# A two-layer decoder on eight cores: LayerNorm sums on ScalarE, key masks on GpSimd, eight buffers for the hidden activations

## The chip, the cores and the metric

One Trainium2 chip, all 8 of its cores. Each core runs the same program on 16 of the 128 sequences. The time is that of the slowest core in microseconds (us). A change of more than 0.5% can be told from none.

## The reference

`x` is 128 sequences of 64 tokens of 128 features. Six layers are added or applied in turn, each to `_layernorm(x)`; two of them also read `ctx_1024`. Cut to what matters:

```
def _layernorm(x, axis=-1, eps=1e-05):
    m = jnp.mean(x, axis=axis, keepdims=True)
    v = jnp.var(x, axis=axis, keepdims=True)
    return (x - m) / jnp.sqrt(v + eps)

x = x + linear_attention(_layernorm(x))            # "la": rope, relu, 16 heads
x = x + mlstm(_layernorm(x), ctx, ctx)             # "ml": 8 heads, gates, running maxima, own norm
x = x + silu_experts(_layernorm(x))                # "r0" routes, "se": 8 experts top 2 and 2 shared
x = x + self_attention(_layernorm(x))              # "at", first half: 16 heads of 8, causal, rope
x = x + cross_attention(_layernorm(x), ctx, ctx)   # "at", second half
x = x + linear_experts(_layernorm(x))              # "r1" routes, "le": 20 experts, top 2
```

In this chain the layers `self_attention` and `linear_experts` have details (their own residual, biases, a GELU gate) that the change does not touch.

## The kernel before

A core holds its 1,024 tokens as 8 tiles of 128 tokens (`g.x`), worked on in 4 groups of 2 tiles (`TG = 2`), numbered 0 to 3 (0 to 7 in `at`, where 4 to 7 are the cross attention). Nothing of `x` leaves the chip between the layers. Weights come in five packs by DMA at the start.

The order of all work is written out by hand in the table `STEPS`: for each layer, engine and kind of step it has one tick per group (or per unit). Every engine walks through the ticks and issues, at each one, the steps that are due; within an engine the instructions then run strictly in this order. Engines are tied together only by semaphores: a step that waits blocks all that is behind it on its engine. A step is named here by layer, kind and group, as `ml.roots2`. `zeros` says how many matmuls of zeros (`Idle.work`, L295) TensorE does ahead of a step.

The mLSTM's LayerNorm, ahead of its queries, goes through these steps for each group: on VectorE `ml.stats` (two `bn_stats` L341 and two `bn_aggr` L344), on ScalarE `ml.roots` (an Ln L353 and an Exp L357 that give 1/sqrt), on GpSimd `ml.shifts` (L386, one instruction per tile: -mean times 1/sqrt), on ScalarE `ml.norm` (L729, one activation per tile with scale and bias), on TensorE `ml.q_turn` (a transpose), on ScalarE `ml.q_copy` (L734). The gates follow: `ml.gates` on TensorE (L811, L814), `ml.logs` on ScalarE (L718 to L722), `ml.scans` on VectorE (L886 to L906), `ml.args` on GpSimd, `ml.scores` on TensorE (L758 to L771), `ml.exp` on ScalarE (L709), `ml.weigh` on VectorE (L857), and `ml.last`, which has a LayerNorm of its own whose roots are `ml.last_roots`.

The key masks are in `at`: for each group, `km` holds the keys four times, each time with three of every four heads set to zero. ScalarE makes members 0 and 1 (L1411), GpSimd members 2 and 3 (L1336), and `at.scores` (L1459) waits for both.

The hidden activations are in `se`: VectorE writes `hid[:, n % HB, :]` (L1230) for 8 units in each group, from L1175's matmul and L1154's SiLU. Units 0 to 5 are then weighed into `hw` (L1237); units 6 and 7 are read by the down projection (L1208) itself. A buffer can be written again when its reader is done (L1228). Unit 7 has 64 rows only; the other 64 rows of its buffer meet zeros in the weights.

Of the kernel before, what the change touches and what calls it, by code (L numbers as in the profile page):

```python
# [6 lines left out]
ALU = mybir.AluOpType  # L7
# [4 lines left out]
P = 128  # L12
# [25 lines left out]
            "final": (12, 20, 30, 39),  # L38
            "out": (7, 13, 21, 26),
            "sums": (6, 11, 18, 23),  # L40
            "roots": (0, 2, 3, 10),
            "norm": (1, 4, 8, 14),
            "rope": (5, 9, 15, 24),
# [7 lines left out]
            "add": (12, 17, 25, 29),  # L51
            "weigh": (9, 14, 18, 23),
# [3 lines left out]
            "out": (8, 11, 16, 20),  # L56
# [5 lines left out]
            "values": (31, 32, 40, 41, 46, 47, 53, 54),  # L62
# [6 lines left out]
            "floor_exp": (35, 44, 51, 62),  # L69
            "exp": (33, 42, 50, 58),  # L70
            "logs": (25, 36, 46, 54),
            "q_copy": (22, 34, 43, 52),
            "k_copy": (16, 32, 37, 47),
            "roots": (17, 28, 38, 45),
            "last_roots": (41, 49, 57, -1),
            "norm": (19, 31, 40, 48),
# [4 lines left out]
            "masks": (10, 15, 21, 25),  # L81
            "values": (14, 16, 18, 23),
# [4 lines left out]
            "weigh": (24, 32, 37, 43),  # L87
            "last": (28, 34, 40, 47),
            "add": (31, 36, 41, 52),
            "stats": (13, 19, 27, 30),  # L90
            "scans": (21, 26, 33, 39),
# [4 lines left out]
            "turn": (48, 50, 55, 72),  # L96
# [3 lines left out]
            "copy": (56, 59, 63, 76),  # L100
            "exp": (61, 82),
            "roots": (53, 55, 60, -1),
# [7 lines left out]
            "weights": (46, 75),  # L110
            "stats": (35, 38, 42, 55),
            "best": (44, 68),
            "second": (45, 70),
# [9 lines left out]
            "copy": (216, 225, 229, 240),  # L123
            "exp": (230, 239, 244),
            "roots": (205, 219, 227, 236),
            "gelu": (226, 231, 242),
            "norm": (206, 220, 228, 237),
# [6 lines left out]
            "weights": (198, 209, 216),  # L134
            "stats": (184, 190, 194, 204),
            "best": (196, 200, 212),
            "second": (197, 207, 213),
# [4 lines left out]
            "up": (56, 57, 58, 60, 61, 62, 65, 68, 70, 73, 80, 83, 86, 88, 93, 94, 99, 100, 104, 106, 108, 115, 116, 118, 125, 129, 130, 135, 139, 140, 141, 149),  # L142
            "parts": (59, 76, 95, 120),
            "weight": (63, 64, 69, 71, 77, 78, 87, 91, 92, 96, 101, 103, 107, 109, 111, 121, 124, 126, 138, 142, 145, 146, 150, 153),
            "down": (66, 67, 74, 75, 81, 82, 84, 85, 90, 97, 98, 102, 105, 110, 112, 113, 119, 122, 123, 127, 128, 131, 132, 134, 143, 148, 151, 152, 157, 158, 159, 164),
# [3 lines left out]
            "casts": (27, 29, 70),  # L149
            "out": (83, 95, 106, 119),  # L150
            "silu": (64, 65, 66, 69, 71, 72, 73, 74, 75, 78, 79, 81, 84, 85, 86, 89, 90, 91, 92, 93, 96, 97, 98, 99, 101, 102, 103, 107, 108, 109, 112, 113),
            "part": (67, 77, 87, 100),
            "rest": (68, 80, 88, 104),
        },
        "dve": {
            "add": (77, 97, 111, 135),
            "hidden": (48, 49, 50, 54, 58, 59, 61, 63, 66, 67, 72, 74, 76, 80, 81, 85, 89, 90, 93, 94, 96, 100, 101, 104, 106, 109, 113, 117, 118, 121, 124, 125),
            "weigh": (56, 57, 60, 62, 64, 65, 73, 78, 79, 82, 86, 87, 92, 95, 99, 102, 103, 108, 116, 120, 122, 123, 126, 127),
            "rest": (51, 69, 83, 105),
            "part": (53, 71, 88, 112),  # L160
# [8 lines left out]
            "turn": (165, 169, 174, 176, 180, 185, 188, 190, 197, 201, 203, 208, 213, 216, 220, 223, 226, 230, 235, 237, 242, 245, 248, 251, 254, 257, 259, 261, 263, 266, 268, 272),  # L169
# [7 lines left out]
            "masks": (154, 155, 161, 162, 170, 171, 177, 178, 182, 186, 191, 192, 198, 200, 209, 211),  # L177
        },
        "act": {
            "final": (146, 155, 167, 178, 199, 214, 223, 234),  # L180
            "values": (115, 124, 138, 153, 164, 179, 190, 211),
            "qk": (-1, -1, -1, -1, 161, 175, 187, 195),
            "exp": (117, 118, 121, 128, 131, 132, 135, 140, 141, 142, 148, 151, 154, 156, 162, 166, 171, 172, 180, 181, 184, 185, 191, 196, 201, 202, 203, 208, 209, 213, 217, 222),
            "turn": (120, 123, 129, 130, 133, 137, 139, 143, 147, 149, 152, 157, 160, 165, 168, 169, 174, 177, 183, 186, 192, 194, 197, 200, 204, 207, 210, 212, 215, 218, 221, 224),
            "rows": (105, 111, 126, 136, 158, 170, 182, 193),
            "masks": (114, 122, 134, 145, 163, 176, 188, 198),
            "roots": (-1, -1, 116, 125, 150, 159, 173, 189),
            "base": (94, 110, 127, 144, -1, -1, -1, -1),
# [9 lines left out]
            "casts": (22,),  # L198
            "bias": (107,),
            "add": (151, 157, 165, 171, 183, 189, 193, 202),  # L200
            "rotate_q": (114, 130, 140, 147, -1, -1, -1, -1),
            "weigh": (144, 153, 161, 168, 178, 186, 192, 195),
            "max": (128, 129, 133, 134, 137, 138, 142, 143, 145, 146, 149, 150, 155, 156, 159, 160, 163, 164, 169, 170, 173, 174, 175, 176, 179, 180, 181, 182, 185, 187, 188, 191),
            "rotate_rest": (115, 132, 141, 148, -1, -1, -1, -1),
            "norm": (91, 110, 131, 139, 154, 162, 167, 177),
            "stats": (84, 98, 119, 136, 152, 158, 166, 172),
# [10 lines left out]
            "parts": (238, 245, 248, 250),  # L217
            "products": (232, 233, 235, 241, 243, 246, 247, 249),
        },
        "dve": {  # L220
            "products": (199, 201, 203, 205, 206, 208, 211, 214, 215, 218, 219, 221),
            "add": (210, 217, 220, 222),
# [21 lines left out]
        "at_rows": (1, 0, 2, 0, 1, 0, 1, 0),  # L244
        "at_weigh": (0, 0, 0, 0, 0, 3, 0, 1),
# [66 lines left out]
class LayerNorm:  # L312
# [6 lines left out]
    def __init__(self, g, name, tiles, by_pool=(), twice=False, by_act=False):  # L319
        self.eps, self.tables, self.by_pool, self.twice = g.ln_eps, g.tables, by_pool, twice  # L320
        self.roots_of = 2 if twice else 1
        if by_pool:
            self.v, self.halves = (g.sb(f"{name}_{k}", [P, self.roots_of, TG]) for k in ("shifted", "halves"))
            self.halves_set = g.sem(name + "_halves_set")
        self.st = g.sb(name + "_st", [P, tiles, 6])
        self.mv = g.sb(name + "_mv", [P, tiles, 2])
        self.log = g.sb(name + "_log", [P, self.roots_of, tiles])
        self.rstd = g.sb(name + "_rstd", [P, self.roots_of, tiles])
        self.step, self.root_step = g.sem(name + "_step"), g.sem(name + "_root_step")
        if by_act:  # L330
            self.shift, self.shifted = g.sb(name + "_shift", [P, tiles]), g.sem(name + "_shifted")
        self.seen = self.rooted = 0
# [13 lines left out]

    def roots(self, act, first):
# [5 lines left out]
        act.activation(self.log[:, 0, q], self.mv[:, q, 1], ACT.Ln, bias=self.eps[:, 0:1]).then_inc(self.root_step, 1)  # L353
# [28 lines left out]
    def shifts(self, pool, first, call):  # L382

        pool.wait_ge(self.root_step, self.steps_before(call + 1))
        for n in range(first, first + TG):
# [209 lines left out]
def mlstm(g, x_ready):  # L595
# [28 lines left out]
    ln, ln_h = LayerNorm(g, "ml_ln", g.tiles, by_act=True), LayerNorm(g, "ml_lnh", TG, by_pool=[N - 1])  # L624
# [72 lines left out]
    def act(act, t):  # L697
# [25 lines left out]
        for j in due(on_act["norm"], t):  # L723
# [128 lines left out]
    def dve(dve, t):  # L852
# [239 lines left out]
def silu_experts(g, router, x_ready):  # L1092
# [4 lines left out]
    HB = 4  # L1097
# [30 lines left out]
    def setup_pool(pool):  # L1128
        pool.memset(rw[:, :, :], 0.0).then_inc(cleared, 1)
        pool.memset(sel[:, :, :], 0.0).then_inc(cleared, 1)  # L1130
        pool.wait_ge(cleared, 2)

# [32 lines left out]
    def pe(pe, t):  # L1165
# [32 lines left out]
        for n in due(on_pe["down"], t):  # L1198
# [4 lines left out]
            else:  # L1203
                pe.wait_ge(hid_done, n + 1)
# [44 lines left out]
def softmax_attentions(g, x_ready):  # L1249
# [75 lines left out]
    def pool(pool, t):  # L1325
# [5 lines left out]
        for j in due(on_pool["masks"], t):  # L1331
# [3 lines left out]
            for m in range(M // 2, M):  # L1335
# [28 lines left out]
    def act(act, t):  # L1364
# [41 lines left out]
        for j in due(on_act["masks"], t):  # L1406
# [13 lines left out]
    def pe(pe, t):  # L1420
# [23 lines left out]
        for k in due(on_pe["scores"], t):  # L1444
            j = k // PPG
            u = j % 2
            if k % PPG == 0:
                pe.wait_ge(km_done, j + 1)
                pe.wait_ge(mask_done, M // 2 * (j + 1))
# [550 lines left out]
```

## Time and profile before

| | |
|---|---|
| time, median of 3 runs | 247.35 us (247.24 to 248.4) |
| the profiled execution | 247.07 us, of which 245.0 us are the span of its slowest core, core 2 |
| TensorE busy | 228.6 us, 93% of the span |
| VectorE busy | 187.9 us, 77% |
| ScalarE busy | 155.1 us, 63% |
| GpSimd busy | 76.4 us, 31% |

The span is the time from a core's first to its last instruction; the 2.07 us around it belong to the start and end of the program. "Busy" is the sum of the instructions' own times, so matmuls of zeros count as busy, and pipelined matmuls make TensorE look fuller than it is. In views of the profile, names of engines are PE (TensorE), DVE (VectorE), ACT (ScalarE), POOL (GpSimd).

### The profile page before, as it was taken

To read this page: it belongs to the slowest core of one execution; us is meant where nothing else is said; L and a number is where in the kernel's file an instruction comes from. 1 tells how busy PE (TensorE), PEld (TensorE's weight loads), DVE (VectorE), ACT (ScalarE), POOL (GpSimd) and SP (SyncE) were. 2 spreads that over 40 slices of the span, in tenths; PEclk is the share of its full clock that TensorE was granted. 3 is DMA by queue.
4 is the path that set the end of the run, shared out by engine and by line. 5 is a ranking of instruction groups with operands and counts; after the bars stand their busy time and mean duration, and the time that the engine had idled before them with its cause. 6 is when DMAs were issued, how large, how long until landed. Compare 5 with 4: busy or idle time off the path is not lost.

```text
span 245.0 us, 6137 instructions; the slowest of 8 cores (242.6 to 245.0 us)
## 1 busy us (share of the span) xinstructions
PE 228.6 (93%) x2199; PEld 157.4 (64%) x2199; DVE 187.9 (77%) x592; ACT 155.1 (63%) x404; POOL 76.4 (31%) x139
## 2 busy tenths in 40 slices
PE   8699988889999999999899998978999999999995
PEld 2356766666778777886676877856766734444455
DVE  2649879888968867588998887588767498999952
ACT  2336856543735633347889787789988783877630
POOL 8364455462140012150450413203100004262700
PEclk9889999999999999999999998999999999999999
DMA  6999300000000000000000000000000000000000
GB/s 157 303 328 329 116 0 4 3 3 1 3 0 0 3 1 1 0 0 3 0 3 4 0 4 3 0 3 3 0 3 5 0 0 3 0 0 23 21 24 21
DMA packets 2189, 8.41 MB, mean 34 GB/s; under 512 B 240, under 2 KB 1264, under 8 KB 1776
## 3 DMA queue, kind: packets, MB, share of 16 engines
q1 hardware_dynamic: 1872, 7.36, 9.4%
q10 hardware_dynamic: 288, 0.66, 1.1%
q8 instruction: 18, 0.29, 0.5%
q14 instruction: 11, 0.09, 0.1%
HBM read 7.50 MB, written 0.52 MB: 33 GB/s over the span
## 4 chain that ended last, share of the span: by engine, by line
PE 60%; DVE 16%; ACT 12%; issue 7%; DMA 2%; POOL 1%; SPq 0%; DVEq 0%; ACTq 0%; POOLq 0%
PE psum L1686 14%; PE psum L1175 6%; PE psum L1511 5%; PE psum L1434 4%; PE psum L1208 4%; PE psum L454 2%; DMA x<-in_x 2%; PE psum L1711 2%; ACT at_pT L1388 2%; ACT at_vB L1361 2%; PE psum L1527 2%; PE psum L1459 1%; DVE at_nm L1573 1%; PE psum L1491 1%; DVE se_hid L1230 1%
## 5 line engine op out<-in xcount | busy, mean ns | idle before, releaser
L1686 PE MATMUL psum<-pack_last,r_xT 128*128 128x512 f32 x80 | 37.3, 598 | 0.1
L1175 PE MATMUL psum<-r_xT,pack_late 128*128 128x256 f32 x120 | 30.4, 385 | 0.7 <-DVE se_hid L1230 0.5
L1573 DVE TENSOR_REDUCE at_nm<-psum 128x8 f32<-128x512 f32 x32 | 21.8, 682 | 7.2 <-PE psum L1459 7.0
L1730 DVE SCALAR_TENSOR_TENSOR le_acc<-psum,r_rw,le_acc 128x128 f32<-128x128 f32 x88 | 23.7, 343 | 2.6 <-issue 1.9
L1175 PEld LDWEIGHTS psum<-r_xT,pack_late 128*128 128x128 f32 x120 | 21.5, 190 | 5.4 <-DVE se_hid L1230 2.4
L1652 ACT ACTIVATE le_prod<-psum,r_rw 128x128 f32<-128x128 f32 x64 | 17.2, 373 | 11.4 <-PE psum L1686 11.4
L1577 DVE TENSOR_TENSOR at_prob<-psum,at_nm 128x512 f32<-128x512 f32 x32 | 22.1, 692 | 1.1
L1434 PE MATMUL psum<-pack_first,at_prob 128*128 128x128 f32 x128 | 20.7, 286 | 2.4 <-ACT at_pT L1388 2.0
L1686 PEld LDWEIGHTS psum<-pack_last,r_xT 128*128 128x128 f32 x80 | 13.9, 190 | 13.6 <-issue 11.3
L1388 ACT ACTIVATE at_pT<-psum 128x512 f32<-128x512 f32 x32 | 18.9, 592 | 4.8 <-PE psum L1434 4.4
L1383 ACT ACTIVATE at_prob<-at_prob 128x512 f32<-128x512 f32 x32 | 19.3, 627 | 1.6 <-DVE at_prob L1577 1.4
L1154 ACT ACTIVATE se_act_g<-psum 128x256 f32<-128x256 f32 x28 | 10.4, 381 | 14.3 <-PE psum L1175 8.2
L1434 PEld LDWEIGHTS psum<-pack_first,at_prob 128*128 128x128 f32 x128 | 14.7, 144 | 6.5 <-issue 4.2
L1511 PEld LDWEIGHTS psum<-at_vB,at_pT 128*64 128x64 f32 x512 | 16.1, 139 | 3.8 <-issue 2.8
L1511 PE MATMUL psum<-at_vB,at_pT 128*64 128x18 f32 x512 | 17.4, 213 | 0.0
L295 PE MATMUL psum<-idle_zeros 128*128 128x512 bf16 x49 | 15.5, 419 | 1.0 <-POOL idle_zeros L288 1.0
L1230 DVE TENSOR_TENSOR se_hid<-psum,se_act_g 128x256 f32<-128x256 f32 (+1 forms) x32 | 12.8, 417 | 4.1 <-ACT se_act_g L1154 1.8
L308 ACT ACT_TABLE_LOAD x11 | 14.1, 1283 | 1.8 <-POOL ln_eps L1861 1.6
L1336 POOL TENSOR_TENSOR at_km<-at_ra,pack_late 128x256 f32<-128x256 f32 x16 | 9.5, 612 | 17.2 <-ACT at_ra L1377 16.9
L1341 POOL TENSOR_TENSOR at_ra<-at_ra,at_rb 128x256 f32<-128x256 f32 x8 | 5.7, 730 | 25.8 <-DVE at_rb L1541 25.8
L1208 PE MATMUL psum<-se_hw,pack_late 128*128 128x256 f32 x48 | 13.4, 385 | 0.0
L1237 DVE TENSOR_TENSOR se_hw<-psum,se_hid 128x256 f32<-128x256 f32 x24 | 9.7, 419 | 4.0 <-PE psum L1196 3.3
(227 smaller groups left out, 488.4 us busy)
## 6 DMA issues: line engine op xcount, KB each, us to landing
pack_late<-in_late SPq DMA_DIRECT2D x1, 2796.0 KB, 18.9
pack_last<-in_last SPq DMA_DIRECT2D x1, 1420.5 KB, 24.5
ctx_rows<-in_ctx_rows SPq DMA_DIRECT2D x1, 1024.0 KB, 10.3
x<-in_x SPq DMA_DIRECT2D x4, 128.0 KB, 6.3
ctx_tokens<-in_ctx SPq DMA_DIRECT2D x1, 512.0 KB, 19.7
out<-x SPq DMA_DIRECT2D x4, 128.0 KB, 1.7
pack_mid<-in_mid SPq DMA_DIRECT2D x1, 409.0 KB, 7.3
pack_early<-in_early ACTq DMA_DIRECT2D x1, 392.0 KB, 6.5
```

What stands on the lines that cost most here:

```text
L295: pe.matmul(bank.ap, self.zeros[:, :], self.zeros[:, :].unsqueeze(1).to_broadcast([P, bank.ap.shape[-1] // P, P]), start=True, stop=True)
L1175: mm = pe.matmul(bank.ap[:, TOK * half:TOK * half + TOK], w1[:, half, unit, :], xT[:, TOK * k:TOK * k + TOK], start=True, stop=True)
L1208: mm = pe.matmul(out_ps, w2[:, unit, :], by_unit, start=(unit == 0), stop=(unit == UNITS - 1))
L1383: act.activation(p, p, ACT.Exp, scale=SCALE).then_inc(exp_done, 1)
L1388: act.activation(pT[:, k % 2, half, :], pT_b.ap, ACT.Copy).then_inc(pT_done, 1)
L1434: mm = pe.transpose(pT_b.ap[:, P * c:P * c + P], prob[:, k % 2, gr, P * pr:P * pr + P], g.ident[:, :])
L1511: mm = pe.matmul(o_ps[q, k % PPG, 2 * VW * n:2 * VW * n + 2 * VW], pT[:, k % 2, half, P * c + SEQ * i:P * c + SEQ * i + SEQ], vB[:, j % VB ...
L1573: dve.tensor_reduce(nm[:, k % 2, gs, :], scores(half), AX.X, ALU.max).then_inc(nm_done, 1)
L1577: dve.tensor_tensor(prob[:, k % 2, gs, :].rearrange("p g (m k) -> p g m k", m=M), scores(half), nm[:, k % 2, gs, :].unsqueeze(3).to_broadc ...
L1652: op = act.activation(prod[:, j % 2, q, i, d], act_bank(n, q).ap[:, d], ACT.Copy, scale=rw[:, TG * j + q, C * c + e:C * c + e + 1])
L1686: pe.matmul(bank.ap, xT[:, P * m:P * m + P], we[:, c, :], start=True, stop=True).then_inc(ready, 1)
L1730: dve.scalar_tensor_tensor(out=acc[:, j % 2, q, :], in0=dve_bank(n, q).ap[:, D * e:D * e + D], scalar=rw[:, TG * j + q, C * c + e:C * c + ...
```

## The change

There are three, and an order in `STEPS` made anew around them.

1. The statistics of the mLSTM's LayerNorm go from VectorE to ScalarE. `ml.stats` becomes `ml.sums`: for each of the two tiles an activation Identity with scale -1/D whose accumulated output is the negative mean, then for each an activation Square with that as bias, whose accumulated output is the sum of squared deviations. `ml.roots` reads that sum with a scale of 1/D. `ml.shifts` is one `tensor_tensor` for both tiles. Three casts that stood in `ml.stats0` stay on VectorE as `ml.casts0`.
2. Of the key masks ScalarE makes member 0 alone, GpSimd members 1 to 3.
3. `hid` has 8 buffers in place of 4; GpSimd sets the unused 64 rows of unit 7's buffer to zero once.

```
 class LayerNorm:
+    def sums(self, act, tiles):
+        if self.seen:
+            act.wait_ge(self.step, 2 * TG * self.seen)
+        for k, (n, rows) in enumerate(tiles):
+            act.activation(self.spare[:, 0, k, :], rows, ACT.Identity, scale=-1.0 / D, accum_out=self.negative[:, n:n + 1]).then_inc(self.step, 1)
+        for k, (n, rows) in enumerate(tiles):
+            act.wait_ge(self.step, 2 * TG * self.seen + k + 1)
+            act.activation(self.spare[:, 1, k, :], rows, ACT.Square, bias=self.negative[:, n:n + 1], accum_out=self.squares[:, n:n + 1]).then_inc(self.step, 1)
+        self.seen += 1
     def roots(self, act, first):
-        act.activation(self.log[:, 0, q], self.mv[:, q, 1], ACT.Ln, bias=self.eps[:, 0:1])
+        act.activation(self.log[:, 0, q], self.squares[:, q], ACT.Ln, bias=self.eps[:, 0:1], scale=1.0 / D)
     def shifts(self, pool, first, call):
+        pool.tensor_tensor(self.shift[:, q], self.negative[:, q], self.rstd[:, 0, q], ALU.mult)
 mlstm, act:
+        for j in due(on_act["sums"], t):
+            act.wait_ge(*x_ready(j))
+            ln.sums(act, group_rows(g, j))
 mlstm, dve:
-        for j in due(on_dve["stats"], t):
-            dve.wait_ge(*x_ready(j))
-            ln.statistics(dve, group_rows(g, j))
+        for j in due(on_dve["casts"], t):
 silu_experts:
-    HB = 4
+    HB = 8
+        pool.memset(hid[HALF:P, UNITS - 1, :], 0.0).then_inc(cleared, 1)
 softmax_attentions, pool:
-            for m in range(M // 2, M):
+            for m in range(1, M):
 softmax_attentions, act:
-            for m in range(M // 2):
-                op = act.activation(km[:, j % 2, :, m, :], by_row(ra[:, j % 2, 1, :]), ACT.Copy, scale=m_member[:, m:m + 1])
-            op.then_inc(km_done, 1)
+            act.activation(km[:, j % 2, :, 0, :], by_row(ra[:, j % 2, 1, :]), ACT.Copy, scale=m_member[:, 0:1]).then_inc(km_done, 1)
```

Where the ticks put the new steps in ScalarE's order (before, then after; unchanged parts left out):

```
... la.rope2  ml.k_copy0 ml.roots0          la.sums2 ml.norm0 la.final1 la.out2 ml.q_copy0 ...
... la.rope2  ml.sums0 ml.roots0 ml.k_copy0 la.sums2 ml.norm0 la.final1 la.out2 ml.q_copy0 ...
... ml.logs0          la.out3 se.casts0 ml.roots1 se.casts1 la.final2 ml.norm1 ml.k_copy1 ml.exp0 ...
... ml.logs0 ml.sums1 la.out3 se.casts0 ml.roots1 se.casts1 la.final2 ml.norm1 ml.k_copy1 ml.exp0 ...
... ml.k_copy2 ml.roots2 la.final3          ml.norm2 ml.last_roots0 ml.exp1          ml.q_copy2 ...
... ml.k_copy2 ml.sums2 la.final3 ml.roots2 ml.norm2 ml.last_roots0 ml.exp1 ml.sums3 ml.q_copy2 ...
```

VectorE's order is the same without the four `ml.stats`; on the other engines some ten neighbouring steps change places, nearly all in `se` and later. The matmuls of zeros go from 49 to 56: 4 more ahead of `la.final3` and 3 fewer ahead of `ml.floor_turn1`, 1 more ahead of `la.sums0`, 1 fewer ahead of `ml.scores3`, 1 more and 4 more ahead of `at.weigh2` and `at.weigh3`, 1 fewer each ahead of `at.weigh5` and `at.rows4`, 3 more ahead of `r1.turn3`.

## Rows read from the trace of the kernel before

**Rows 1.** The page: busy time by engine; matmuls of zeros (mean ns of one).
```profile
PE 228.6 (93%) x2199; PEld 157.4 (64%) x2199; DVE 187.9 (77%) x592; ACT 155.1 (63%) x404; POOL 76.4 (31%) x139
...
L295 PE MATMUL psum<-idle_zeros 128*128 128x512 bf16 x49 | 15.5, 419 | 1.0 <-POOL idle_zeros L288 1.0
```

**Rows 2.** Spans and granted clocks of two cores.
```profile
core 1: 244.4 us, clock 0.993
core 2: 245.0 us, clock 0.986
```

**Rows 3.** Stretches of 12 us: length, busy PE, PEld, DVE, ACT, POOL, then granted clock.
```profile
36.00:48.00 12.00, 10.98 (x206) 7.93 (x202) 10.75 (x47) 6.59 (x21) 6.94 (x16) 1.00 0.02 3
...
84.00:96.00 12.00, 11.88 (x62) 9.29 (x61) 8.19 (x29) 4.88 (x13) 2.28 (x6) 1.00 0.01 3
...
156.00:168.00 12.00, 10.54 (x161) 7.91 (x158) 9.65 (x21) 10.70 (x28) 3.06 (x5) 1.00 0.01 1
```

**Rows 4.** Groups by form: busy us, mean ns of one | idle before.
```profile
L1383 ACT ACTIVATE at_prob<-at_prob 128x512 f32<-128x512 f32 x32 | 19.3, 627 | 1.6 <-DVE at_prob L1577 1.4
...
L1411 ACT ACTIVATE at_km<-at_ra,pack_late 128x256 f32<-128x256 f32 x16 | 7.2, 502 | 0.8 <-POOL at_ra L1341 0.7
...
L729 ACT ACTIVATE ml_q_tok<-x,ml_ln_shift,ml_ln_rstd 128x128 f32<-128x128 f32 x8 | 3.5, 484 | 0.7 <-POOL ml_ln_shift L386 0.6
...
L386 POOL TENSOR_SCALAR ml_ln_shift<-ml_ln_mv,ml_ln_rstd 128x1 f32<-128x1 f32 x8 | 2.0, 265 | 6.9 <-ACT ml_ln_rstd L357 6.8
...
L357 ACT ACTIVATE ml_ln_rstd<-ml_ln_log 128x2 f32<-128x2 f32 x4 | 0.8, 204 | 0.1
```

**Rows 5.** ScalarE's timeline, groups 0 and 1: start, us, [idle before].
```profile
20.96 0.39 ACT L740 ACTIVATE ml_kT<-psum 128x256 f32<-128x256 f32 x1
21.48 0.29 ACT L353 ACTIVATE ml_ln_log<-ml_ln_mv,ln_eps 128x2 f32<-128x2 f32 x1
...
21.92 0.61 ACT L529 ACTIVATE la_qk<-la_ra 128x512 f32<-128x512 f32 x1
...
27.44 0.37 ACT L524 ACTIVATE la_qT<-psum 128x256 f32<-128x256 f32 x1
```

**Rows 6.** VectorE's timeline.
```profile
22.93 0.69 DVE L582 TENSOR_TENSOR la_ra<-psum,pack_early 128x512 f32<-128x512 f32 x1 [0.18 <-PE psum L454]
...
40.30 0.48 DVE L341 BATCH_NORM_STATS2 ml_ln_st<-x 128x6 f32<-128x128 f32 x2
...
40.92 0.58 DVE L866 SCALAR_TENSOR_TENSOR ml_hn<-ml_h,ml_lnh_mv,pack_mid 128x128 f32<-128x128 f32 x2
...
43.46 0.23 DVE L889 TENSOR_TENSOR ml_f_min<-ml_f_min,ml_f_abs 128x64 f32<-128x64 f32 x1
```

**Rows 7.** TensorE's timeline.
```profile
28.48 0.71 PE L502 MATMUL psum<-la_kvm,la_qT 128*64 128x144 f32 x8
...
41.80 0.32 PE L811 MATMUL psum<-ml_qT,pack_mid 128*32 128x64 f32 x8 [0.64 <-ACT ml_fl L703]
```

**Rows 8.** ScalarE's timeline, groups 2 and 3.
```profile
37.39 0.29 ACT L353 ACTIVATE ml_ln_log<-ml_ln_mv,ln_eps 128x2 f32<-128x2 f32 x1 [2.06 <-DVE ml_ln_mv L344]
...
40.12 1.00 ACT L709 ACTIVATE ml_dE<-psum 128x1024 f32<-128x1024 f32 x1
41.20 0.38 ACT L734 ACTIVATE ml_qT<-psum 128x256 f32<-128x256 f32 x1
```

**Rows 9.** VectorE's timeline in the silu experts.
```profile
90.95 0.86 DVE L1230 TENSOR_TENSOR se_hid<-psum,se_act_g 128x256 f32<-128x256 f32 x2 [1.60 <-PE psum L1208]
```

**Rows 10.** The chain that ended last, at a key mask.
```profile
118.74 0.80 ACT at_km L1411 x2
```

**Rows 11.** GpSimd's timeline at the masks of group 4.
```profile
147.61 1.18 POOL L1336 TENSOR_TENSOR at_km<-at_ra,pack_late 128x256 f32<-128x256 f32 x2 [5.98 <-ACT at_ra L1377]
```

**Rows 12.** TensorE's timeline behind the masks of group 4.
```profile
148.90 0.69 PE L1459 MATMUL psum<-at_km,at_ra 32*64 32x256 f32 x16 [0.28 <-ACT at_km L1411]
...
150.65 0.90 PE L1434 MATMUL psum<-pack_first,at_prob 128*128 128x128 f32 x4 [0.67 <-ACT at_pT L1388]
```

More of the change, by code:

```diff
@@ L68 @@
         "act": {
[L69 to L76, printed above, removed]
+            "floor_exp": (37, 48, 55, 65),
+            "exp": (35, 45, 54, 62),
+            "logs": (26, 38, 50, 58),
+            "q_copy": (23, 36, 47, 56),
+            "k_copy": (18, 34, 39, 51),
+            "roots": (17, 30, 42, 49),
+            "last_roots": (44, 53, 61, -1),
+            "norm": (20, 33, 43, 52),
+            "sums": (16, 27, 40, 46),
         },
@@ L86 @@
         "dve": {
[L87 to L91, printed above, removed]
+            "weigh": (23, 29, 34, 40),
+            "last": (26, 31, 37, 44),
+            "add": (28, 33, 38, 49),
+            "scans": (20, 25, 30, 36),
+            "casts": (13,),
         },
@@ L99 @@
         "act": {
-            "copy": (56, 59, 63, 76),
-            "exp": (61, 82),
-            "roots": (53, 55, 60, -1),
+            "copy": (60, 64, 67, 79),
+            "exp": (66, 86),
+            "roots": (57, 59, 63, -1),
         },
@@ L122 @@
         "act": {
[L123 to L127, printed above, removed]
+            "copy": (220, 229, 233, 242),
+            "exp": (234, 244, 249),
+            "roots": (209, 223, 231, 240),
+            "gelu": (230, 235, 246),
+            "norm": (210, 224, 232, 241),
         },
@@ L148 @@
         "act": {
[L149 to L153, printed above, removed]
+            "casts": (29, 31, 74),
+            "out": (87, 98, 110, 123),
+            "silu": (68, 69, 70, 72, 75, 76, 77, 78, 80, 81, 83, 85, 88, 89, 90, 93, 94, 95, 96, 99, 100, 101, 102, 103, 105, 106, 107, 111, 112, 113, 116, 117),
+            "part": (71, 82, 91, 104),
+            "rest": (73, 84, 92, 108),
         },
         "dve": {
[L156 to L160, printed above, removed]
+            "add": (74, 94, 108, 132),
+            "hidden": (45, 46, 48, 51, 55, 56, 58, 60, 63, 64, 69, 71, 73, 77, 78, 82, 86, 87, 90, 91, 93, 97, 98, 101, 103, 106, 110, 114, 115, 118, 121, 122),
+            "weigh": (53, 54, 57, 59, 61, 62, 70, 75, 76, 79, 83, 84, 89, 92, 96, 99, 100, 105, 113, 117, 119, 120, 123, 124),
+            "rest": (47, 66, 80, 102),
+            "part": (50, 68, 85, 109),
         },
@@ L331, in __init__ @@
             self.shift, self.shifted = g.sb(name + "_shift", [P, tiles]), g.sem(name + "_shifted")
+        self.sums_by_act = sums_by_act
+        if sums_by_act:
+            self.negative, self.squares = (g.sb(f"{name}_{k}", [P, tiles]) for k in ("negative", "squares"))
+            self.spare = g.sb(name + "_spare", [P, 2, TG, D])
         self.seen = self.rooted = 0
@@ L384, in shifts @@
         pool.wait_ge(self.root_step, self.steps_before(call + 1))
+        if self.sums_by_act:
+            q = slice(first, first + TG)
+            pool.tensor_tensor(self.shift[:, q], self.negative[:, q], self.rstd[:, 0, q], ALU.mult).then_inc(self.shifted, TG)
+            return
         for n in range(first, first + TG):
```

122 lines of the change are left out of this document (64 added, 58 removed).

## The prediction, as it was made

> **What bounds the kernel now.** I read the page first. There the reader is to see TensorE at 93%, VectorE at 77%, ScalarE at 63% [rows 1], and that such shares are averages over stages with different limits. So the stretches come next [rows 3]. In the silu experts TensorE is busy 11.88 of 12 us: no other engine can win anything there unless it is TensorE that gets less to do, and it does not. In the mLSTM VectorE has 10.75 of 12 us and ScalarE 6.59, TensorE 10.98 with small matmuls. In the attentions ScalarE has 10.70 and TensorE 10.54 of 12. So each part of the change falls into a stage with a limit of its own: the sums into the mLSTM, where VectorE is full; the buffers into the experts, where TensorE is; the masks into the attentions, where ScalarE is.
>
> Then I followed the steps in time, engine by engine, since the order on each engine is fixed and what counts is who stands behind a longer step. The rows without a bracket started with no idle time of their engine before them; a bracket says how long it sat idle and for whom. Two rows of the cores say what one stretch of low clock costs: core 2 has a mean clock of 0.986 against 0.993 on core 1, and a span only 0.6 us longer [rows 2].
>
> **What one call of the sums costs ScalarE (S).** The trace of before has no activation with an accumulated output, so S is bounded from rows. Without operands per partition, 2 elements take 204 ns and 512 take 627 ns [rows 4], 0.83 ns for each element, so 128 elements take about 0.31 us. With two such operands 128 elements take 0.484 us [rows 4], so with one about 0.40 us. Neighbours overlap a little (two masks of 0.502 us are 0.80 us of the chain [rows 4, 10]); I take 0.09 us for each. Low end: two Identity at 0.22, two Square at 0.31, and the last one's 0.09 of tail, 1.15 us, if the accumulated output is free. High end: each of the four has another small instruction behind it that reads the accumulator out, as short as the smallest activation here, 0.204 us [rows 4]: 1.95 us. I take the middle, 1.5, since nothing in the rows decides between them. What it takes off VectorE is read from the same group: bn_stats starts at 40.30 and the next work at 40.92 [rows 6], 0.62 us for each of four groups. On GpSimd one shift of 265 ns instead of two [rows 4] gives back about 0.2 us.
>
> The Trainium skill, ScalarE: Activation LUTs, section Rules for kernel authors, says to put adds and multiplies on VectorE and not on ScalarE. The rows point the same way for this size: 0.62 us there against 1.15 to 1.95 here. By that rule alone the move would be a loss; by the sum below it is one because of where the calls stand.
>
> **Where S stands in the mLSTM, step by step (S = 1.5).**
> 1. `ml.sums0` stands ahead of `ml.roots0`, `ml.k_copy0` and `la.sums2`. ScalarE is free at 20.96, had no idle time from there on, and `la.sums2` began at 21.92 [rows 5]. It now begins at 20.96 + 1.5 + 0.44 for the roots (21.48 to 21.92) + 0.3 for the copy and hand-over, about 23.2: S - 0.2, or 1.3 us late. `la.rope3` on VectorE needs it, and had 0.4 us to spare (21.92 + 0.61 = 22.53 against 22.93 [rows 5, 6]): about 0.9 late. All behind it, through GpSimd's rotation and TensorE to `ml.logs0`, is late by that: S - 0.6.
> 2. `ml.sums1` stands between `ml.logs0` and `la.out3`, where ScalarE had no idle time (27.44 [rows 5]). `la.out3` comes 0.9 + 1.5 = 2.4 late. TensorE waits for it at 28.48 [rows 7]; the copy was done at 27.81, so 0.67 is to spare: 1.75 late, 2S - 1.25. Behind this wait on TensorE are `ml.scores0`, the floor, `ml.q_turn1` and with them `ml.exp0` and `ml.weigh0`. VectorE's full stretch only begins behind them, so its 0.62 us saved so far buy nothing.
> 3. `ml.sums2` stands where ScalarE sat idle for 2.06 us waiting for VectorE's statistics (37.39 [rows 8]). It fits in there and costs nothing; this cover is gone from S = 2.06 on. VectorE's 0.62 us less and GpSimd's 0.2 take about 0.2 off up to `ml.exp1`: 1.55 late.
> 4. `ml.sums3` stands between `ml.exp1` and `ml.q_copy2`, again with no idle time (40.12 + 1.00, then 41.20 [rows 8]). `ml.q_copy2` is 1.55 + 1.5 = 3.05 late, less 0.1. TensorE already waited at `ml.gates2` (41.80, for the floor's Exp right behind the same copy [rows 7]), so the gates, `ml.logs2` and then `ml.scans2` on VectorE (L889 at 43.46 [rows 6]) are late by the whole of it: 3S - 1.55, or 2.95 us. Behind that scan VectorE has nearly no idle time up to the router, so nothing is taken back.
>
> The silu experts then start 2.95 us later, on a TensorE that is full. Bounds from S: 1.9 us and 4.3 us.
>
> **The hidden buffers.** They remove VectorE's wait of 1.60 us for a down projection (90.95 [rows 9]). That lies beside a TensorE that is busy 11.88 of 12 us [rows 3], so I cost it at nothing; if the cover were gone it would give those 1.60 us. The memset is in the setup, ahead of the first work. The few neighbours that change places in `se` are the same work: 0.
>
> **The key masks.** ScalarE loses one activation of 0.50 us [rows 4] in each of 8 groups, 4.0 us less overlap, about 3.4. GpSimd's pair takes 1.18 us [rows 11]; a third makes 1.77. What counts is where masks are on the path: at 118.74 both are in the chain with 0.80 us [rows 10], half of which is 0.4. In group 4 ScalarE gives 0.4, but GpSimd now ends at 147.61 + 1.77 = 149.38, where TensorE began the scores at 148.90 [rows 11, 12]: they are 0.5 late, and 0.67 of idle time behind them (at 150.65 [rows 12]) takes it up. So this group gives 0.2 or so, and the other six something where ScalarE is what TensorE waits for. ScalarE has 10.70 us of work in a stretch of 12 [rows 3], so I take a third of the 3.4 us: -1.2. Bounds: 0 (all of it becomes waiting for GpSimd) and -2.4.
>
> **Matmuls of zeros.** One has a mean of 419 ns on the page, with overlap [rows 1]. One more ahead of `la.sums0` stands in the first transposes' way: +0.2, bounds 0 and 0.4. The others stand where TensorE waits, or, as the 4 ahead of `at.weigh3`, cost some tenths and may spare the low clock behind them, 0.6 us by the two cores [rows 2]: 0.
>
> **Sum.** 247.07 (the profiled execution: 245.0 of span and 2.07 around it) + 2.95 - 1.2 + 0.2 + 0 = 249.0. The median of the runs is 0.28 above the profiled execution: 249.3 us.
>
> **The rivals.**
> - *VectorE's relief decides.* VectorE is full in the mLSTM [rows 3], the four calls leave it, and ScalarE had idle time of the size of S (2.06 us at 37.39 [rows 8]). If the four calls mostly fall into such gaps, three groups give 0.62 each and the masks their 1.2: 247.35 - 1.9 - 1.2 = 244.3. It decides from S of about 0.9 downwards, where 3S - 1.55 is no more than what the masks give back; or if the slacks in steps 1, 2 and 4 are each half a microsecond larger than I read them. For it: the full VectorE. Against it: three of the four calls stand where ScalarE had no gap. The Trainium skill, Perfetto Trace Analysis, section Identifying the Most-Contended Engine, says to optimise the engine with the highest occupancy first; of the two that is VectorE, 77% against 63%, and the trace agrees on the shares.
> - *It cancels.* The accumulated output is free (S = 1.15, steps 1 to 4 give 1.9) and the masks give their 2.4: 246.9 with the zeros' 0.2 within the half percent around no change, as is one call less on the path: 247.3.
> - *The clock falls in the new wait.* Between `ml.q_turn2` and `ml.gates2` TensorE sat idle 0.64 us [rows 7]; now it would be near 2.5 us. Should the granted clock go from 2.4 to 1.2 GHz behind it, that costs by the two cores 0.6 us, and more in a stage without slack, up to 1.7: 251.0.
> - *The masks do nothing*, as GpSimd's third comes too late each time: 249.3 + 1.2 = 250.5. I count it to the forecast's own range.
>
> **How the numbers follow.** Forecast with S from 1.15 to 1.95: 0.49, its own range 248.0 to 250.8. VectorE's relief: 0.21. It cancels: 0.20. The clock falls: 0.10. Faster by over 0.5% (below 246.1): 0.22, the relief and a part of the cancelling. Within 0.5%: 0.22. Slower (above 248.6): 0.56. The range from 245.6 to 251.4 leaves out most of the relief case above and the worst of the clock case, 2 in 10.
>
> **What would show it.** Right: four accumulating activations per group that take 1.15 to 1.95 us together on ScalarE; `la.out3` on TensorE (L502) at about 30.2 instead of 28.48; `ml.gates2` at about 44.8 instead of 41.80 after a wait for ScalarE; the experts' first up projection some 3 us later than before; the way from there to the last instruction about 1.2 us shorter; TensorE waiting for GpSimd at the scores of group 4. Wrong: S outside its bounds; gaps on VectorE around `ml.scans2` that stay under 1 us; a way through the experts that changes by more than half a microsecond; a time through the attentions that is unchanged.

## The result, and the profile after

The changed kernel takes 260.91 us in the median of 4 runs (259.8 to 261.86); the kernel before took 247.3 on the same chip. The ratio is 1.052, with a 95% interval of 1.046 to 1.058: slower, as forecast, but by 13.6 us and not by 2, and far above the range. (Executions in which a whole die was disturbed are left out of the ratios here and below, not always out of the medians; the ratios of experiments 2 and 3 rest on two executions each.) The profiled execution took 261.86 us, its slowest core 259.6.

The page of the changed kernel, the lines that answer to [rows 1]:
```profile
PE 239.8 (92%) x2206; PEld 162.9 (63%) x2206; DVE 187.1 (72%) x576; ACT 157.9 (61%) x428; POOL 80.1 (31%) x144
...
L296 PE MATMUL psum<-idle_zeros 128*128 128x512 bf16 x56 | 20.7, 482 | 1.0 <-POOL idle_zeros L289 1.0
```
TensorE is busy for 11 us more than before, and a matmul of zeros, which is the same work, takes 482 ns in the mean instead of 419. The change adds seven of these: at the page's 15.5 us for 49, in which overlaps count once, 2.2 of the 11 us. The next view, spans and clocks of three of the eight cores, answers to [rows 2]:
```profile
core 5: 248.0 us, clock 1.000
core 6: 259.6 us, clock 0.947
core 7: 257.7 us, clock 0.954
```
The span goes with the clock: the last core of the 4 runs took 257.6 to 259.6 us at clocks of 0.941 to 0.947, cores at 1.000 took 247.9 to 249.4. Which core falls changes: core 4 has 0.986 here and is the last one in the three other runs. So there are two questions: why a core whose clock never fell takes 248.0, and why the others fell. For the second, stretches of 12 us of core 6 (length, busy PE, PEld, DVE, ACT, POOL, then the granted clock), as in [rows 3]:
```profile
36.00:48.00 12.00, 9.51 (x166) 6.80 (x158) 7.27 (x23) 8.54 (x34) 4.33 (x10) 0.96 0.01 2
48.00:60.00 12.00, 11.08 (x166) 7.43 (x166) 7.34 (x30) 5.06 (x17) 4.21 (x9) 0.61 0.01 1
60.00:72.00 12.00, 12.00 (x104) 7.75 (x102) 6.86 (x24) 3.48 (x11) 4.05 (x7) 0.54 0.01 1
72.00:84.00 12.00, 11.36 (x87) 8.36 (x87) 10.11 (x43) 6.17 (x14) 2.67 (x6) 1.00 0.01 2
```
From about 51 to 71 us the granted clock is 0.50, which is 1.2 GHz, and TensorE looks busier for it: 12.00 of 12 us. VectorE, which had 10.75 us in the mLSTM before [rows 3], has 7.34 and 6.86. (Falls lie elsewhere too: on core 1 the clock is 0.76 and 0.53 in the stretches from 24 to 48 us.) TensorE's timeline of core 6 shows what came ahead of the fall and what it costs:
```profile
48.06 0.32 PE L837 MATMUL psum<-ml_qT,pack_mid 128*32 128x64 f32 x8 [1.73 <-ACT ml_fl L726]
...
51.27 1.99 PE L784 MATMUL psum<-ml_qT,ml_kE 32*128 32x64 f32 x32
```
The first is `ml.gates2` behind the wait that the prediction had seen coming; the second is a set of scores that takes 1.12 us at full clock. The Trainium skill, TensorE: Matmul & The Clock Gate, section HAM oscillation, describes a kernel in which TensorE waits for a transfer ahead of every tile and falls back to the lower clock each time. The trace agrees in kind only: here the wait is for ScalarE, it is one of 1.73 us, and about 20 us at half clock begin some 2.5 us behind it.

For the first question I read core 5 of the changed kernel against core 7 of the kernel before, both at 1.000 throughout. Positions count from the second projection of linear attention, since the cores start at slightly different times. TensorE's timeline of the kernel before, core 7:
```profile
11.49 1.53 PE L454 MATMUL psum<-pack_first,la_xnT 128*128 128x384 f32 x4 [1.74 <-ACT la_vo L543]
...
27.44 0.71 PE L502 MATMUL psum<-la_kvm,la_qT 128*64 128x144 f32 x8
...
40.76 0.32 PE L811 MATMUL psum<-ml_qT,pack_mid 128*32 128x64 f32 x8 [0.64 <-ACT ml_fl L703]
...
60.11 2.75 PE L1175 MATMUL psum<-r_xT,pack_late 128*128 128x256 f32 x12
```
and of the changed kernel, core 5:
```profile
10.95 1.53 PE L477 MATMUL psum<-pack_first,la_xnT 128*128 128x384 f32 x4 [1.74 <-ACT la_vo L566]
...
29.03 0.71 PE L525 MATMUL psum<-la_kvm,la_qT 128*64 128x144 f32 x8
...
39.65 1.04 PE L296 MATMUL psum<-idle_zeros 128*128 128x512 bf16 x4
...
43.57 0.32 PE L837 MATMUL psum<-ml_qT,pack_mid 128*32 128x64 f32 x8 [1.73 <-ACT ml_fl L726]
...
62.17 1.03 PE L1201 MATMUL psum<-r_xT,pack_late 128*128 128x256 f32 x4
...
159.75 1.03 PE L296 MATMUL psum<-idle_zeros 128*128 128x512 bf16 x4
...
216.13 0.81 PE L296 MATMUL psum<-idle_zeros 128*128 128x512 bf16 x3
```
`la.out3` is 18.08 behind the projection instead of 15.95, so 2.13 late (forecast 1.75); `ml.gates2` 32.62 instead of 29.27, so 3.35 late (forecast 2.95). The experts' first up projection is 51.22 behind instead of 48.62, 2.60 late (forecast 2.95), but the new order has also drawn it forward. ScalarE's timeline there shows the call that does it, answering to [rows 8]:
```profile
41.62 0.31 ACT L357 ACTIVATE ml_ln_spare<-x 128x128 f32<-128x128 f32 x1
41.84 0.19 ACT L357 ACTIVATION_READ_ACCUMULATOR ml_ln_spare<-x 128x1 f32 x1
...
42.22 0.39 ACT L360 ACTIVATE ml_ln_spare<-x,ml_ln_negative 128x128 f32<-128x128 f32 x1
42.52 0.19 ACT L360 ACTIVATION_READ_ACCUMULATOR ml_ln_spare<-x,ml_ln_negative 128x1 f32 x1
...
42.99 0.36 ACT L760 ACTIVATE ml_qT<-psum 128x256 f32<-128x256 f32 x1
```
41.62 to 42.99 is S = 1.37 us. Up to here the forecast holds to some tenths. But the span of this core is 248.0 against 242.6, 5.4 more where the sum had 1.95. Of the rest some 2 us stand in the groups of zeros in these rows, and 0.9 at the very end; the experiments tell them apart.

### The profile page after: what moved, and what is told of

Same layout as the page of the kernel before. It is cut to its first block, busy times and chain, and to the rows that moved or that the text cites. A ratio compares the mean times of both kernels' runs of the same rounds, so it can differ in the third digit from the quotient of the medians.

```text
span 259.6 us, 6166 instructions; the slowest of 8 cores (248.0 to 259.6 us)
## 1 busy us (share of the span) xinstructions
PE 239.8 (92%) x2206; PEld 162.9 (63%) x2206; DVE 187.1 (72%) x576; ACT 157.9 (61%) x428; POOL 80.1 (31%) x144
## 4 chain that ended last, share of the span: by engine, by line
PE 61%; DVE 15%; ACT 13%; issue 6%; DMA 3%; POOL 0%; SPq 0%; ACTq 0%; DVEq 0%
PE psum L1201 7%; DVE le_acc L1756 5%; PE psum L1236 5%; PE psum L1712 5%; PE psum L1460 4%; PE psum L1537 4%; PE psum L296 4%; DMA x<-in_x 3%; PE psum L784 2%; ACT at_pT L1416 2%; PE psum L813 2%; PE psum L1485 2%; PE psum L1737 2%; PE psum L1553 2%; PE psum L792 2%
## 5 line engine op out<-in xcount | busy, mean ns | idle before, releaser
L296 PE MATMUL psum<-idle_zeros 128*128 128x512 bf16 x56 | 20.7, 482 | 1.0 <-POOL idle_zeros L289 1.0
L1460 PE MATMUL psum<-pack_first,at_prob 128*128 128x128 f32 x128 | 19.9, 278 | 1.6 <-ACT at_pT L1416 1.3
L1364 POOL TENSOR_TENSOR at_km<-at_ra,pack_late 128x256 f32<-128x256 f32 x24 | 14.1, 614 | 16.9 <-ACT at_ra L1405 16.6
```

The costliest lines, as they stand in the source:

```text
L296: pe.matmul(bank.ap, self.zeros[:, :], self.zeros[:, :].unsqueeze(1).to_broadcast([P, bank.ap.shape[-1] // P, P]), start=True, stop=True)
L1460: mm = pe.transpose(pT_b.ap[:, P * c:P * c + P], prob[:, k % 2, gr, P * pr:P * pr + P], g.ident[:, :])
```

## The experiments

Twelve kernels in three batches, each beside 17 runs of the kernel before on the same chip. The theory after the result: the four sums delay the mLSTM by some 3 us, and the waits this opens on TensorE let its clock fall. The rivals: masks or buffers, the new order of the rest, or the matmuls of zeros that moved.

**1. Masks and buffers alone**, in the kernel before: its order, its zeros, statistics on VectorE.
```
-            for m in range(M // 2, M):      # GpSimd; ScalarE has the rest
+            for m in range(1, M):
-    HB = 4
+    HB = 8
```


> The kernel before with only the key masks (one on ScalarE, three on GpSimd) and the eight buffers of inner activations; statistics stay on VectorE and the order is that of before. Theory 1 (ScalarE's sums delay the mLSTM and the gaps they open on TensorE let its clock fall): 246 to 247.5 us, ratio 0.995 to 1.001, clocks of all cores 0.98 to 1.00. Theory 2 (the masks on GpSimd or the longer-lived buffers cause the loss): 255 us or more.

Measured: 246.93 us, ratio 0.996 [0.992, 1.001]. On cores at clock 1.000 the median span is 241.6 us, against 242.5 of the kernel before. Masks and buffers are innocent, and worth 0.9 us. The clocks are a little below the expectation: 9 of 96 cores are under 0.98, the lowest at 0.971.

**2. Statistics back on VectorE**, all else as changed.
```
-        for j in due(on_act["sums"], t):
-            ln.sums(act, group_rows(g, j))
+        for j in due(on_dve["stats"], t):
+            ln.statistics(dve, group_rows(g, j))
```


> The changed kernel with the statistics ahead of the mLSTM queries put back on VectorE at their places of before, and ScalarE's sums taken out; masks, buffers, the other places in the order and the matmuls of zeros as changed. Theory 1: the loss is gone, 246.5 to 249 us, ratio 0.997 to 1.007, no core below 0.98. Theory 3 (the rest of the new order, or the three matmuls of zeros that the change took from ahead of the floors of group 1, cause the fall of the clock): 254 us or more, slowest core below 0.96.

Measured: 255.26 us, ratio 1.026 [1.017, 1.036], with a lowest clock of 0.956 in the median of its executions. A miss: the loss does not go away with the sums. A second cause sits in the order or in the zeros.

**3. The sums without masks and buffers**, order and zeros as changed (the edit of run 1 reversed).

> The changed kernel with masks (two on ScalarE, two on GpSimd) and buffers (four) as before; only the sums on ScalarE and the new order stay. Theory 1: as slow as the changed kernel or up to 1.2 us slower, 259 to 263 us, ratio 1.045 to 1.065, several cores below 0.97 with their half-clock stretches between 27 and 70 us. Theory 2: below 250 us.

Measured: 259.84 us, ratio 1.048 [1.039, 1.056], over half of the cores below 0.98. As theory 1 has it.

**4. The changed kernel with its waits filled.**
```
-        "la_sums": (1, 0, 0, 0),
+        "la_sums": (1, 0, 3, 0),
+        "ml_k_turn": (0, 5, 0, 0),       # new calls of idle.work ahead of
+        "ml_gates": (0, 2, 7, 2),        # the key turns and the gates
```


> The changed kernel with 19 more matmuls of zeros in the gaps on TensorE in the first 50 us: 3 ahead of the sums of the third group of linear attention, 5 ahead of the key turn of mLSTM group 1, 2, 7 and 2 ahead of the gates of groups 1, 2 and 3. Nothing else is changed: ScalarE's sums delay the mLSTM as before. Theory 1: the clock holds, all cores above 0.98, and what is left is the delay alone, 248 to 251 us, ratio 1.003 to 1.015. Theory 4 (the loss beyond 4 us is the delay itself or contention, and the low clock only follows it): 256 us or more.

Measured: 252.71 us, ratio 1.019 [1.013, 1.024]; none of 40 cores below 0.993. Nineteen matmuls without any use take 8 us off. The clock is worth that much, and the delay does not depend on it. But what is left is above the bound given: cores at 1.000 still need 248.5 us.

**5. The edits of code in the old order**, with the old zeros: the four sums put in, nothing else moved.
```
   "act": k_copy0 | la.out3 | roots2 | q_copy2
+         sums0   | sums1   | sums2  | sums3     each ahead of these
```


> All three edits of code as in the changed kernel, but every engine's order and every matmul of zeros are those of the kernel before, with ScalarE's four sums alone put in (ahead of the first key copy, of the fourth query copy of linear attention, of the third roots and of the third query copy of the mLSTM) and VectorE's statistics taken out. Theory A (the sums delay the mLSTM by some 3.3 us, the masks give 0.9 back, and the new order costs some 2.5 us more of its own): a core whose clock never falls needs 244 to 245.5 us of span, against 242 in the kernel before and 248 in the changed one; on the slowest core 248 to 256 us, by how often the clock falls. Theory B (the new order only follows from the delay and costs nothing of its own): such a core needs 247 to 248.5 us.

Measured: 258.48 us, ratio 1.044 [1.038, 1.050]. So the sums let the clock fall with the old zeros in place. In the stretches of core 3 the clock is 0.76, 0.93, 0.50, 0.68 from 24 to 72 us. Cores at 0.999 need 244.8 to 245.6 us (one at 1.000 had 246.2): theory A for the delay. The slowest cores of six of the seven executions need 254.3 to 257.6 us, in part above its bound of 256, and the seventh far more.

**6. The changed kernel with the old zeros** (the table "zeros" of before).

> The changed kernel with the table of matmuls of zeros of the kernel before: three ahead of the floors of mLSTM group 1 and one ahead of the scores of group 3 come back, four ahead of the last projection of linear attention go, as do the few that the change added in the later stages. If the fillers moved by the change are what lets the clock fall: 250 to 253 us and no core below 0.98 in most runs. If the waits that the sums open let it fall whatever stands there: 256 us or more, ratio 1.035 or more.

Measured: 258.68 us, ratio 1.048 [1.043, 1.052]. The moved zeros alone don't explain the fall. But cores at 1.000 need 246.1 us instead of 248.0: the new table costs 1.9 us that has nothing to do with the clock.

**7. Run 2 with the old zeros.**

> The changed kernel with the statistics back on VectorE and the matmuls of zeros of the kernel before (the last run of the statistics with these matmuls restored as well). If the clock fell there for lack of the three matmuls ahead of the floors of group 1: the clock now holds, no core below 0.98 in most runs, and the time is 247.5 to 250.5 us. If something else of the new order lets it fall: 253 us or more as with the new matmuls.

Measured: 247.99 us, ratio 1.002 [0.999, 1.005], and 242.8 us on cores at 1.000 (245.3 in run 2). The second cause is the table. TensorE's timeline of run 2, core 0:
```profile
37.58 1.04 PE L295 MATMUL psum<-idle_zeros 128*128 128x512 bf16 x4
38.46 0.61 PE L506 MATMUL psum<-pack_early,la_atT 128*128 128x128 f32 x4
...
42.47 1.20 PE L809 MATMUL psum<-ml_vB,ml_cT 128*64 128x34 f32 x32 [1.02 <-DVE ml_cT L879]
...
44.15 1.99 PE L780 MATMUL psum<-ml_qT,ml_kE 32*128 32x64 f32 x32
```
and of run 7, core 2:
```profile
37.33 0.71 PE L506 MATMUL psum<-pack_early,la_atT 128*128 128x128 f32 x4
37.88 0.81 PE L295 MATMUL psum<-idle_zeros 128*128 128x512 bf16 x3
...
41.45 1.26 PE L809 MATMUL psum<-ml_vB,ml_cT 128*64 128x34 f32 x32 [0.38 <-DVE ml_cT L879]
...
42.96 1.12 PE L780 MATMUL psum<-ml_qT,ml_kE 32*128 32x64 f32 x32
```
The four zeros ahead of `la.final3` hold up the last projection of linear attention, on which VectorE waits; TensorE then waits 1.02 us for VectorE instead of 0.38, and the scores behind it are at half clock. The three zeros ahead of the floor had stood behind that projection and did not hold it up. That this group and none of the others that moved lets the clock fall is read from the timelines; it was not put back alone. A filler in the wrong place makes the wait that it is there to fill.

**8. Run 5 with 14 matmuls of zeros** ahead of the key turn and the gates (the rows "ml_k_turn" and "ml_gates" of run 4).

> The kernel of the old order with ScalarE's sums put in, and 14 of the 19 added matmuls of zeros of the filled run besides: five ahead of the key turn of mLSTM group 1, and 2, 7 and 2 ahead of the gates of groups 1 to 3. Theory A: clock held, span of every core 244 to 246 us, time 247.5 to 249.5 us, the forecast that was made for this change. Theory B: 251 to 253 us, as with the new order filled.

Measured: 249.85 us, ratio 1.011 [1.007, 1.014], every core at 0.992 or above but one at 0.986, most at 1.000. Its timeline, core 5:
```profile
10.82 1.53 PE L479 MATMUL psum<-pack_first,la_xnT 128*128 128x384 f32 x4 [1.74 <-ACT la_vo L568]
...
41.25 1.67 PE L298 MATMUL psum<-idle_zeros 128*128 128x512 bf16 x7
43.13 0.32 PE L840 MATMUL psum<-ml_qT,pack_mid 128*32 128x64 f32 x8 [0.20 <-ACT ml_fl L728]
```
32.31 behind the projection: 3.04 late, but with 0.20 us of idle time in front. The time is 0.35 us above the range that theory A gave. It is close to the 249.3 forecast for the changed kernel, but by luck: at clock 1.000 this kernel needs 3.2 us more than the one before (245.7 against 242.5), where the forecast had 1.95, and the fillers hold a clock that falls now and then in the kernel before.

**9 and 10. One wait filled at a time**, in run 5: seven zeros ahead of `ml.gates2` (run 9), or five ahead of `ml.k_turn1` (run 10).

> The kernel of the old order with the sums put in, and of the added matmuls of zeros only the seven ahead of the gates of mLSTM group 2, in the longest wait (1.8 us). If the clock falls in that wait alone: it holds on all cores, 249.5 to 251 us. If the wait of 1.4 us ahead of the key turn of group 1 lets it fall as well: the falls that begin between 36 and 48 us go, those that begin between 24 and 36 us stay on two or three cores, and the time is 252 to 256 us.

> The counterpart: the old order with the sums, and only the five matmuls of zeros ahead of the key turn of group 1. The falls that begin between 24 and 36 us go, those of the wait ahead of the gates of group 2 stay: 255 to 259 us, ratio 1.03 to 1.05.

Measured: 250.56 us, ratio 1.011 [1.005, 1.018] for run 9, and 256.86, 1.039 [1.032, 1.047] for run 10. The stretches 24 to 36, 36 to 48 and 48 to 60 us of a core that fell: run 9, core 5,
```profile
24.00:36.00 12.00, 10.47 (x133) 7.41 (x132) 6.71 (x20) 8.17 (x27) 5.98 (x13) 0.81 0.19 70
36.00:48.00 12.00, 11.39 (x196) 8.38 (x192) 7.57 (x23) 8.96 (x35) 3.17 (x9) 0.91 0.01 2
48.00:60.00 12.00, 10.76 (x221) 7.54 (x209) 9.97 (x42) 5.73 (x19) 6.47 (x12) 1.00 0.01 3
```
and run 10, core 1:
```profile
24.00:36.00 12.00, 11.35 (x194) 8.35 (x194) 7.35 (x22) 9.37 (x30) 5.29 (x11) 1.00 0.15 56
36.00:48.00 12.00, 9.95 (x164) 7.53 (x168) 7.98 (x30) 8.44 (x35) 4.12 (x10) 0.84 0.01 3
48.00:60.00 12.00, 11.53 (x133) 7.26 (x129) 7.18 (x29) 3.77 (x13) 3.72 (x7) 0.50 0.00 1
```
Each filler removes the falls behind its own wait and leaves those of the other. Of the eight cores of the profiled execution, three are below 1.00 from 24 to 36 us in run 5, three in run 9 and none in run 10; from 48 to 60 us it is six, none and seven. The wait ahead of the gates costs most: what comes behind it is thin work, and the clock stays low until the silu experts. Run 9 has the falls of its second case and the time of its first: with the gates' wait filled, a fall from the first wait ends by 40 us.

**11. The sums where ScalarE seemed to have time**, old order and zeros.
```
   "act": la.sums2 sums0 roots0 | la.out3 sums1 roots1 | k_copy3 sums3 roots3 norm3 casts0 casts1 last_roots1
```


> The three edits of code in the old order and with the old matmuls of zeros, none added, but ScalarE's sums stand where ScalarE has time: the first behind the query and key sums of the third group, the second behind the fourth query copy of linear attention, the fourth behind the key copy of group 3; and the two casts of the expert selectors (0.83 us each) go from between them to where ScalarE waits 2.7 us. If place alone decides what the sums cost: their delay of the gates of group 2 falls from 3.0 to about 1 us, the waits on TensorE shrink with it, a core whose clock never falls needs 241.5 to 243.5 us (245.0 with the sums at the places of the change), and the time is 246 to 249 us. If statistics on ScalarE cost what they take wherever they stand: 250 us or more.

Measured: 250.03 us, ratio 1.008 [1.005, 1.011], 5 of 96 cores below 0.98, and 245.2 us on cores at 1.000: half a miss. TensorE's timeline, core 4:
```profile
11.05 1.53 PE L477 MATMUL psum<-pack_first,la_xnT 128*128 128x384 f32 x4 [1.74 <-ACT la_vo L566]
...
41.79 0.32 PE L837 MATMUL psum<-ml_qT,pack_mid 128*32 128x64 f32 x8 [0.64 <-ACT ml_fl L726]
...
47.28 0.71 PE L792 MATMUL psum<-pack_mid,ml_argL 32*128 32x256 f32 x8 [0.90 <-POOL ml_argL L691]
```
`ml.gates2` is 30.74 behind the projection, 1.47 late instead of 3.04, its wait is 0.64 as before the change, and with no filler at all the clock holds. So the place decides the clock (in run 5 over half of the cores are below 0.98), though two casts moved along with the sums. The time did not come down with it: ScalarE's wait of 2.7 us now holds a sums call (about 1.5), roots, the query copy and both casts, which end at 48.45, and the next roots and exponentials stand behind them. No cover was left there.

**12. The best of it**: run 1 with nine matmuls of zeros in the waits that the kernel before already had.
```
+        "la_wait": (0, 5, 0, 0),         # ahead of the second projection, in the bank of y
+        "ml_gates": (0, 1, 2, 1),
```


> Masks and eight buffers alone on the kernel before (the one of the three edits that gained), with nine matmuls of zeros added: five in the 1.8 us that TensorE waits ahead of the second projection of linear attention, and 1, 2 and 1 ahead of the gates of mLSTM groups 1 to 3. If the clock's few falls in the kernel before come from these waits: no core below 0.993, span of every core 241 to 242.5 us, time 244.5 to 246 us, ratio 0.985 to 0.995. If they come from elsewhere: as without the added matmuls, 246.9 us.

Measured: 244.43 us (243.86 to 244.61), ratio 0.987 [0.983, 0.991]; no core below 0.999. This beats both kernels. The work is that of run 1, whose lowest clock was 0.979 in the median run: the 2.5 us between them (2.3 by the ratios, as the chips differ) are clock alone, since cores at 1.000 need 241.8 and 241.6 us.

## Why the prediction was wrong

*The cost of a call* was right: 1.35 to 1.48 us against the 1.5 taken, with the separate readout of its high end, which adds 0.09 us and not 0.204 (it takes 0.19 in the rows, but overlaps), and activations as long as taken (0.31 and 0.39 against 0.31 and 0.40).

*Steps 1 to 4* were right in mechanism and nearly in size: `la.out3` 2.13 late (1.75), `ml.gates2` 3.35 (2.95), and 3.04 in run 8, where the experts start 3.02 late. The wait ahead of the gates is 1.73 and not the 2.5 that the prediction gave, as TensorE's own steps reach it later. Step 3's cover held, and VectorE's relief bought nothing: its busy time from 36 to 48 us is 8.00 on core 5, and the mLSTM is late all the same. The wait of [rows 9] was free, as costed: in run 1, with the buffers, the way to the attentions is as long as before (second row of the table below).

*The masks* give 0.9 us (run 1), forecast 1.2. The step forecast for group 4 came as written. GpSimd's timeline of the changed kernel, core 5:
```profile
149.85 1.76 POOL L1364 TENSOR_TENSOR at_km<-at_ra,pack_late 128x256 f32<-128x256 f32 x3 [5.74 <-ACT at_ra L1405]
```
and TensorE's:
```profile
151.71 0.69 PE L1485 MATMUL psum<-at_km,at_ra 32*64 32x256 f32 x16 [0.84 <-issue]
...
152.78 0.60 PE L1460 MATMUL psum<-pack_first,at_prob 128*128 128x128 f32 x4
```
The view names no releaser for the 0.84 us, but the scores start 0.10 us behind the end of GpSimd's third mask (151.61): TensorE waits 0.84 instead of 0.28 [rows 12], and the 0.67 that it waited behind them is gone. What the prediction left out is the clock: in the profiled execution of the kernel before, four of eight cores (0, 2, 3 and 4) fall to half clock right behind the second of these waits, at 149 to 151 us, and need 72.05 us instead of 70.55 from the first to the last scores; in those of run 1 and of the changed kernel none falls there. In the new order the masks give less at full clock: the cores at 1.000 of run 3, without masks and buffers, need 247.8 us, those of the changed kernel 248.0. They still give 0.2 in the attentions (70.92 against 70.72), and the 0.9 us at the end, told below, come back with them.

The parts of the span on cores at 1.000, in us, from TensorE's timelines (before, core 7; run 1, core 2; run 7, core 2; changed, core 5):

| | before | run 1 | run 7 | changed |
|---|---|---|---|---|
| second projection to the gates of group 3 | 36.45 | 36.46 | 36.49 | 39.79 |
| from there to the first scores | 62.04 | 62.06 | 62.78 | 62.81 |
| first to last scores | 70.55 | 69.68 | 69.93 | 70.72 |
| last scores to the last router turn | 31.70 | 31.70 | 31.84 | 32.51 |
| last router turn to the last products | 23.82 | 23.82 | 23.82 | 24.67 |

Run 1 against before is masks and buffers; run 7 against run 1 is the new order with the old zeros.

*Matmuls of zeros* was a step that failed. I took them to stand where TensorE waits and priced the new table at +0.2, bounds 0 and 0.4. It costs 1.9 us on a core at 1.000 (run 6 against the changed kernel; 2.5 between runs 7 and 2). The three groups shown above hold 11 matmuls; four take 0.88 us up to the next instruction (37.58 to 38.46 in run 2), 0.22 each, so 2.4 us if none of them lies in a wait, and that is about what was measured; those of the later stages show in rows 3 and 4 of the table (0.8 and 0.7 us, changed against run 7).

*The neighbours that changed places*, priced at 0 as the same work, were another: they cost 0.7 to 1.2 (run 6 against 245.4, below; run 7 against run 1). The table puts 0.7 of it between the gates of group 3 and the first scores. From the experts' first up projection it is more, 51.4 us instead of 49.9, in part because that projection now stands earlier; more than half a microsecond there was a sign that the prediction had named for being wrong. Which of the neighbours does it is not known.

*The clock* was the step that cost most: the sum has no term for it. The rival named the right place and the right cause, but sized it by two cores that differed by one short fall (0.6 us, up to 1.7) and gave it one chance in ten. The same view of the kernel before has a core that never fell:
```profile
core 7: 242.6 us, clock 1.000
```
That is 2.4 us less than core 2, so four times the price was there to be read. On cores at 1.000 the kernel needs 248.0; the slowest core of a run has 258.7 in the median: 10.7 us, where the kernel before has 245.0 (the profiled execution) to 246.5 (a median of the experiments) against 242.5, so 7 to 8 us of the loss are clock. Two things were missed. The fall lasts: what follows is thin work in the mLSTM, and the clock of core 6 comes back only at 71 us, in the silu experts. And the kernel waits for the slowest of eight cores, each of which can fall.

The balance on cores at clock 1.000: 242.5, masks and buffers -0.9, sums in the old order +3.8 (245.4, the middle of the 245.7, 245.3 and 245.1 of runs 8 to 10), the new order +0.7 (run 6), the new zeros +1.9: 248.0. Of the 3.8, 3.0 are the delay of the gates and 0.9 the surprise at the end, below.

## What to carry to other kernels

A wait opened on TensorE is priced twice, as a delay and as a clock; the second is read from what follows the wait, by each core, and it counts for the slowest. Find the few waits ahead of thin stretches and fill those, or close them: nine matmuls of zeros in the right places gained more here (2.3 us) than any of the three edits. But each filler costs its 0.22 us wherever the engine had no wait, and behind a wait of another engine it can make a new one.

## What the runs showed of the hardware

An activation with an accumulated output is two instructions on ScalarE (the rows of the call above); the readout adds 0.09 us to each.

In the last stage two kernels with the same order differ by 0.9 us from the last router turn to the last products: 24.7 us in the eight kernels that have both the sums and the new masks and buffers, 23.8 in the other six. VectorE's timeline of run 8, core 5, near the end:
```profile
226.55 1.90 DVE L1760 SCALAR_TENSOR_TENSOR le_acc<-psum,r_rw,le_acc 128x128 f32<-128x128 f32 x7 [0.20 <-DVE le_acc L1760]
...
229.13 1.19 DVE L1079 TENSOR_TENSOR r_rw<-r_pick,r_den 128x40 f32<-128x40 f32 x1
```
GpSimd's, of the same core:
```profile
229.00 1.26 POOL L1693 TENSOR_TENSOR le_prod<-le_prod 128x512 f32<-128x512 f32 x1
```
and VectorE's of run 12, core 0:
```profile
225.68 0.37 DVE L1055 TENSOR_TENSOR r_rw<-r_pick,r_den 128x40 f32<-128x40 f32 x1
```
A stop of 0.20 us in a chain on VectorE moves a multiply of 40 elements under one of GpSimd's folds, and it takes 1.19 us instead of 0.37, to about the end of that fold (230.26). The multiply has two operands in SBUF. TensorE then waits for the sum behind it. Where the first 0.20 us come from stays open. The same eight kernels also need 2.2 us outside the span of their slowest core, the five other changed ones 1.8 to 1.9 and the kernel before 2.0; whether that has the same cause is not known.

Not tried: one sums call moved at a time, the changed kernel's sums with fewer elements, and each moved group of zeros alone, so the split of the 3.04 us over the four calls rests on the timeline alone.
